# Three groups of VectorE work change places in the attention loop: the moments of the next input now stand ahead of the router's logits and the head variances

## The chip, the core and the metric

The kernel runs on one core of one Trainium2 chip. The metric is the device time of one execution in microseconds (us). In what follows TensorE is also called PE, VectorE DVE, ScalarE ACT, GpSimd POOL, and SyncE, whose queue issues most of the DMAs, SP. The weight loads of TensorE are shown as an engine of their own, PEld.

## The reference

The input has 32 sequences of 512 rows with 512 features each, and a context of the same shape. Two blocks follow each other:

```python
x = x + tanh(g_xattn) * mlstm(layernorm(x), ctx, ctx)   # 8 heads of 64, gates from [q, k, v]
x = x + tanh(g_ffn) * moe(layernorm(x))                 # 8 experts, each takes its n_tok/8 best rows
```

The first is an attention with exponential gates: the scores q·k are weighted with a decay matrix that comes from running sums of log-sigmoid gates, the row sums normalize the result, and each head's 64 outputs are normalized by their own mean and variance. The second computes a softmax over 8 router logits for each row, lets each expert choose its top rows, and runs a silu feed-forward layer on them.

## The kernel before, in words

The program has two phases. The attention phase takes 32 sequences (called b) in a software pipeline, and the expert phase follows it. The change lies in the attention phase.

Iteration i of the attention loop works on several sequences at once. With b1 = i-1, b2 = i-2 and so on, it takes in sequence i (the layer norm of x), turns q and k of sequence b1 and makes its gates, computes decays, scores and products of b2, finishes the heads of b3, adds the result to x and takes the moments of the new x for b4, turns its rows for the router in b5, and makes the router's probabilities of b6. There are 34 iterations (0 to 33) and a tail written by hand. Nothing plans at run time: each engine has its own instruction list, written out by a loop of Python in the order of the code, and executes it strictly in that order. Semaphores tie the lists together, so a waiting instruction holds all that stands behind it in the list of its engine.

The pieces of the DVE list that the change touches are these:

- `row_moments(x2 of b4)`, four `bn_stats` (L903) and four `bn_aggr` (L907) over 512 columns of the attention's result; it is not moved.
- `head_variances(b3)`, five small instructions on 128x32 elements (L944 to L949), the variance of each head's output, written into columns 0 to 31 of `vv`.
- `shifted_logits(b6)`, two small instructions (L921, L922) that read the router's logits from PSUM and write `lt`. The second gives the PSUM bank back (semaphore `td`).
- `row_moments(x of i)`, again L903 and L907, over the input that was loaded for iteration i. It waits for the semaphore of that load, `s_xl`.

All three are followed by `row_variances` (L953), which fills the last 8 columns of `vv` and lets ACT compute a first guess of the reciprocal roots of all 40 columns (L429, L431). Two refining steps on DVE (L84 to L86, L960) then release the semaphore `rr`, for which POOL waits (L233, it scales the heads of b3), and ACT (the layer norms).

The load of x for iteration i is issued by SP in iteration i (L285), after the load of the context for a later step (L281), and only when ACT has finished the second norm of sequence i-5 (L501, semaphore `xf2`), since that sequence lies in the buffer to be overwritten. `xs` has five such buffers. The first five loads are issued at the start.

PSUM bank T[0] is shared by several uses in a fixed turn. In an iteration with b6 alive the router's logits `lt` of b6 are followed there by the gates of b1. PE's `gates(b1)` (L698) begins with the wait that the previous use has been taken, which is the release by L922. What PE has behind it are `product(b2, 1)` (L794, L799), `shift_gates` (L706), decays (L749 to L760), `widths` (L768), scores (L738), and so on up to `chunk_state` of the next iteration (L777), after which the context's buffer is free.

Of the kernel before, what the change touches and what calls it, by code (L numbers as in the profile page):

```python
# [75 lines left out]
def spread(ap, axis, n):  # L76

    ap = ap.unsqueeze(axis)
    return ap.to_broadcast([n if i == axis else s for i, s in enumerate(ap.shape)])
# [9 lines left out]
def attention(nc, io, NB, dram, sm_all, tg, consts, stored, plan):  # L89
# [6 lines left out]
    with ExitStack() as ctx:  # L96
# [60 lines left out]
        def live(b):  # L157
            return 0 <= b < NB
# [44 lines left out]
        def filled(eng, kind, b, k):  # L203

            wait_filled(eng, kind, b, k)
            return bank[kind, b, k]
# [9 lines left out]
        def wait_x2(eng, b):  # L216

            eng.wait_ge(s["x2"], b + 1)
            if b == NB - 1:
                eng.wait_ge(s["x2v"], 1)  # L220
# [27 lines left out]
        with nc.Block() as block:  # L248
# [632 lines left out]
            def _(dve):  # L881
# [18 lines left out]
                def row_moments(src, which):  # L900

                    for j in range(TILES):
                        dve.bn_stats(st[:, which, j, :], src[:, j, :]).then_inc(s["dchain"], 1)  # L903
                    step.line.n += TILES
                    dve.wait_ge(s["dchain"], step.line.n)
                    for j in range(TILES):
                        ins = dve.bn_aggr(mv[:, which, j, :], st[:, which, j, :])  # L907
                    return ins

                def head_sums(b):  # L910

                    dve.wait_ge(s_cd[b % VBUF], 16 * (b // VBUF + 1))
                    if b >= 1:
                        dve.wait_ge(s["vc"], b)
                    dve.tensor_reduce(hs[:, :], kraw[:, b % VBUF, :, :].rearrange("p j (h d) -> p (j h) d", d=DH), AX.X, ALU.add).then_inc(s["hs"], 1)

                def shifted_logits(b):

                    t = filled(dve, "lt", b, 0)
                    l3 = t[:, 0:P].rearrange("p (j n) -> p j n", n=QD)[:, :, 0:NEXP]  # L920
                    step(dve.tensor_reduce(mx[:, :], l3, AX.X, ALU.max))  # L921
                    dve.tensor_tensor(lt[:, :, :], l3, spread(mx[:, :], 2, NEXP), ALU.subtract).then_inc(s["td"], 1)  # L922
# [8 lines left out]
                def square_sums(b, p):  # L931

                    g = PAIRS * b + p
                    dve.wait_ge(s["sq"], g + 1)
                    dve.tensor_reduce(ssq[:, :].rearrange("p (j h) -> p j h", h=HEADS)[:, :, 2 * p:2 * p + 2],
                                      sq[:, g % 2, :, :].rearrange("p j (a d) -> p j a d", d=DH), AX.X, ALU.add).then_inc(s["sr"], 1)

                def head_variances(b):

                    n = nsb[:, b % 2, :, :, :].rearrange("p j h w -> p (j h) w")[:, :, DH:DH + 1]  # L940
                    low_bound = tm[:, b % 2, 1, :, :].rearrange("p j h -> p (j h)").unsqueeze(2)
                    t = top[:, :].unsqueeze(2)
                    dve.wait_ge(s["sq"], PAIRS * (b + 1))
                    step(dve.tensor_tensor(t, n, low_bound, ALU.max))  # L944
                    step(dve.scalar_tensor_tensor(out=t, in0=n, scalar=-1.0, in1=t, op0=ALU.mult, op1=ALU.max))
                    step(dve.tensor_scalar(top[:, :], top[:, :], NORM_EPS, 1e18, ALU.add, ALU.min))
                    step(dve.scalar_tensor_tensor(out=top[:, :], in0=top[:, :], scalar=LN_EPS, in1=top[:, :], op0=ALU.mult, op1=ALU.mult))
                    dve.wait_ge(s["sr"], PAIRS * (b + 1))
                    step(dve.scalar_tensor_tensor(out=vv[:, 0:N1], in0=ssq[:, :], scalar=1.0 / DH, in1=top[:, :], op0=ALU.mult, op1=ALU.add))  # L949

                def row_variances(i):

                    dve.tensor_scalar(vv[:, N1:N1 + 2 * TILES], mv[:, :, :, :].rearrange("p a j v -> p (a j) v")[:, :, 1], LN_EPS, None, ALU.add)\  # L953
                        .then_inc(s["lnv"], 1)
# [55 lines left out]
                def weighted_scores(b, p):  # L1010

                    g = PAIRS * b + p
                    dve.wait_ge(s["qk"], g + 1)
                    dve.wait_ge(s["dd"], g + 1)
                    for par in range(2):
                        c = C[:, 2 * (g % CRING) + par, :]
                        dve.scalar_tensor_tensor(out=c, in0=QK[:, par, :], scalar=DH ** -0.5, in1=c, op0=ALU.mult, op1=ALU.mult)\  # L1017
                           .then_inc(s["cc"], 1)

                def weighted_queries(b, p):  # L1020

                    g = PAIRS * b + p
                    t = filled(dve, "qw", b, p)
                    if g >= 2:
                        dve.wait_ge(s["af"], g - 1)
                    dve.scalar_tensor_tensor(out=qw[:, g % 2, :], in0=qT[:, b % 2, p, P:SEQ], scalar=DH ** -0.5,
                                             in1=t[:, 0:SEQ - P], op0=ALU.mult, op1=ALU.mult).then_inc(s["td"], 1)

                def chunk_states(b):

                    wait_taken(dve, "st", b, 0)
                    for j in range(1, TILES - 1):
                        t = filled(dve, "st", b, j)
                        for c in range(PAIRS):
                            ins = dve.scalar_tensor_tensor(out=S[:, j, c, :], in0=S[:, j - 1, c, :], scalar=gb[:, j - 1, c:c + 1],  # L1035
                                                           in1=t[:, c * VW:(c + 1) * VW], op0=ALU.mult, op1=ALU.add)
                        ins.then_inc(s["td"], 1)
                        wait_taken(dve, "st", b, j)
# [47 lines left out]
                for i in range(NB + 2):  # L1086
                    b1, b2, b3, b4, b6 = i - 1, i - 2, i - 3, i - 4, i - 6

                    if live(b2):
                        weighted_scores(b2, 0)  # L1090
                    if live(b3):
                        square_sums(b3, 1)
                    if live(b2):
                        weighted_queries(b2, 0)
                    if live(b3):
                        square_sums(b3, 2)
                    if live(b1):
                        head_sums(b1)
                    if live(b2):
                        chunk_states(b2)  # L1100
                    if live(b3):
                        square_sums(b3, 3)

                    if live(b2):
                        weighted_queries(b2, 1)
                        weighted_scores(b2, 1)
                    if live(b4):
                        wait_x2(dve, b4)
                        step(row_moments(xs[:, b4 % XBUF, :, :], 1))
                    if live(b3):  # L1110
                        head_variances(b3)
                    if live(b6):
                        shifted_logits(b6)
                    if live(i):
                        dve.wait_ge(s_xl[i % XBUF], 16 * (i // XBUF + 1))
                        step(row_moments(xs[:, i % XBUF, :, :], 0))
                    row_variances(i)
                    if live(b2):
                        weighted_queries(b2, 2)
                    reciprocal_roots(i)  # L1120

                    if live(b2):
                        weighted_scores(b2, 2)
                    if live(b1):
                        gate_runs(b1)
                    if live(b2):
                        weighted_queries(b2, 3)
                    if live(b1):
                        gate_peaks(b1)
                    if live(b2):  # L1130
                        weighted_scores(b2, 3)
                    if live(b1):
                        inner_factors(b1)
                    if live(b2):
                        square_sums(b2, 0)
                    if live(b6):
                        probabilities(b6)
                    if live(b1):
                        turned_gates(b1)
# [692 lines left out]
```

## Time and profile before

| what | value |
|---|---|
| median of 3 runs | 3074.24 us (3072.38 to 3076.78) |
| the profiled execution's own time | 3074.24 us |
| its span in the trace | 3072.5 us |
| PE busy over the span | 2964.4 us (96%) |
| DVE busy over the span | 1832.6 us (60%) |
| ACT busy | 1138.2 us (37%) |
| POOL busy | 1057.8 us (34%) |

The span is the time between the first and the last instruction in the trace, and the profiled execution's own time is 1.7 us longer. The shares are averages over two phases that differ: the attention phase ends at about 1008 us, and the expert phase, in which mostly PE works, fills the rest. In a timeline the columns are the start in us, the duration in us, the engine, the line, the operation and its output and inputs, how many instructions were merged in one row, and in brackets the idle time of the engine ahead of it with what ended it.

### The profile page before, as it was taken

Reading aid. Unit: us, or ns where it says so; the run is one execution under the profiler, and the core shown is the slowest. Engines: PE = TensorE matmul, PEld = TensorE weight load, DVE = VectorE, ACT = ScalarE, POOL = GpSimd, SP = SyncE. Lnnn points to the kernel's source line nnn. Section 1 sums busy time; section 2 is a strip of 40 time slices with the busy share of each in tenths; the row PEclk is TensorE's granted clock in tenths of the full one; section 3 lists DMA queues with packets and bytes.
Section 4 is the critical chain, followed back from the end, with each engine's and each line's share of the span. In section 5 each row is a group of like instructions: output and inputs, shape, how many; then the busy total and the mean of one; then the engine's idle time right before and its main releaser. Section 6 shows DMA issues by size and latency. Waiting matters only on the chain.

```text
span 3072.5 us, 60746 instructions
## 1 busy us (share of the span) xinstructions
PE 2964.4 (96%) x24708; PEld 2398.2 (78%) x24708; DVE 1832.6 (60%) x5124; ACT 1138.2 (37%) x2025; POOL 1057.8 (34%) x1028
## 2 busy tenths in 40 slices
PE   6999999999997599999999999999999999999998
PEld 5888888888886477777777777787787777778886
DVE  6999998999998645354454444445435444444322
ACT  5778787877886311121121121122112112112110
POOL 4767687777766211111112111121112111121111
PEclk9999999999998799999999999999999999999999
DMA  3243434434342422231242131232123214222121
GB/s 129 84 166 113 167 135 144 158 121 167 130 149 104 137 42 35 37 99 31 44 100 47 37 79 34 37 95 62 31 37 88 45 31 110 37 49 58 35 37 23
DMA packets 140062, 250.68 MB, mean 82 GB/s; under 512 B 31457, under 2 KB 31457, under 8 KB 139785
## 3 DMA queue, kind: packets, MB, share of 16 engines
q1 hardware_dynamic: 105784, 170.80, 16.5%
q0 software_dynamic: 28672, 67.65, 12.5%
q10 hardware_dynamic: 5328, 8.36, 0.9%
q8 instruction: 196, 3.21, 0.4%
q14 instruction: 82, 0.66, 0.1%
HBM read 137.23 MB, written 101.19 MB: 78 GB/s over the span
## 4 chain that ended last, share of the span: by engine, by line
PE 63%; DMA 2%; DVE 1%; issue 0%; ACT 0%; POOL 0%; ACTq 0%; DVEq 0%; POOLq 0%
PE DN L1710 31%; PE UP L1684 29%; PE TT L1657 2%; DMA w_raw<-in_L_ffn_W_down 2%; DVE c_hit L1380 0%; DVE down_lo L1246 0%; PE c_bank L1373 0%; ACT z L1629 0%; PE c_bank L1357 0%; DVE c_hit L1401 0%; DVE c_within L1396 0%; ACT down_hi L1240 0%; POOL out_x L1604 0%; DVE mid_lo L1742 0%; DVE c_gained L1433 0%
## 5 line engine op out<-in xcount | busy, mean ns | idle before, releaser
L1604 POOL DMA_INDIRECT out_x<-y,slots x128 | 202.0, 1578 | 1640.5 <-DVE y L1764 1640.5
L1710 PE MATMUL DN<-down_hi,mid_hi 128*128 128x512 f32 x1408 | 579.2, 411 | 0.0
L1629 ACT ACTIVATE z<-UP,bup 128x512 f32<-128x512 f32 (+1 forms) x352 | 240.8, 686 | 853.8 <-PE UP L1684 836.9
L1684 PE MATMUL UP<-xT_hi,up_hi 128*128 128x512 f32 (+1 forms) x1408 | 553.1, 393 | 1.9 <-DVE xT_lo L1721 0.9
L1684 PE MATMUL UP<-xT_hi,up_lo 128*128 128x512 f32 (+1 forms) x1408 | 554.8, 394 | 0.0
L1684 PE MATMUL UP<-xT_lo,up_hi 128*128 128x512 f32 (+1 forms) x1408 | 551.3, 392 | 0.0
L1710 PE MATMUL DN<-down_hi,mid_lo 128*128 128x512 f32 x1280 | 505.1, 395 | 0.0
L1710 PE MATMUL DN<-down_lo,mid_hi 128*128 128x512 f32 x1280 | 504.9, 394 | 0.0
L1740 DVE CAST mid_hi<-z 128x512 fp32r<-128x512 f32 (+1 forms) x352 | 151.1, 429 | 484.3 <-ACT z L1629 484.3
L1613 ACT ACTIVATE xT_hi<-TT 128x512 fp32r<-128x512 f32 x126 | 75.1, 597 | 702.9 <-PE TT L1657 682.9
L1684 PEld LDWEIGHTS UP<-xT_hi,up_hi 128*128 128x128 f32 (+1 forms) x1408 | 259.8, 185 | 68.5 <-ACT z L1629 4.5
L1684 PEld LDWEIGHTS UP<-xT_lo,up_hi 128*128 128x128 f32 (+1 forms) x1408 | 259.3, 184 | 66.7
L1684 PEld LDWEIGHTS UP<-xT_hi,up_lo 128*128 128x128 f32 (+1 forms) x1408 | 259.6, 184 | 65.3
L1710 PEld LDWEIGHTS DN<-down_hi,mid_hi 128*128 128x128 f32 x1408 | 265.6, 189 | 51.9
L1710 PEld LDWEIGHTS DN<-down_hi,mid_lo 128*128 128x128 f32 x1280 | 240.0, 187 | 58.7
L1762 DVE TENSOR_TENSOR y<-DN,bdn 128x512 f32<-128x512 f32 x128 | 88.5, 692 | 330.5 <-PE DN L1710 326.1
L1710 PEld LDWEIGHTS DN<-down_lo,mid_hi 128*128 128x128 f32 x1280 | 241.1, 188 | 46.0
L1742 DVE TENSOR_TENSOR mid_lo<-z,mid_hi 128x512 fp32r<-128x512 f32 (+1 forms) x352 | 244.3, 694 | 12.1
L233 POOL TENSOR_TENSOR nsb<-nsb,rr 128x512 f32<-128x512 f32 x125 | 127.0, 1048 | 225.2 <-DVE nn L960 225.2
L1017 DVE SCALAR_TENSOR_TENSOR C<-QK,C 128x512 f32<-128x512 f32 x256 | 164.7, 685 | 8.5 <-PE QK L738 6.5
L903 DVE BATCH_NORM_STATS2 st<-xs 128x6 f32<-128x512 f32 x248 | 152.9, 679 | 14.4 <-DMA xs<-in_x 14.0
L738 PE MATMUL QK<-qT,kT 64*128 64x128 f32 x2048 | 147.3, 283 | 14.7 <-DVE S L1035 13.6
(263 smaller groups left out, 5005.3 us busy)
## 6 DMA issues: line engine op xcount, KB each, us to landing
xs<-in_x SPq DMA_DIRECT2D x32, 1024.0 KB, 8.3
kraw<-in_ctx SPq DMA_DIRECT2D x32, 1024.0 KB, 5.7
out_x<-xs SPq DMA_DIRECT2D x32, 1024.0 KB, 12.7
rows_scratch<-xfb SPq DMA_DIRECT2D x32, 1024.0 KB, 10.8
w_raw<-in_L_ffn_W_down SPq DMA_DIRECT2D x40, 512.0 KB, 4.4
w_raw<-in_L_ffn_W_up SPq DMA_DIRECT2D x16, 682.5 KB, 4.1
mid_hi<-mid_hi ACTq DMA_DIRECT2D x32, 86.0 KB
mid_lo<-mid_hi ACTq DMA_DIRECT2D x32, 84.0 KB
```

The costliest lines, as they stand in the source:

```text
L233: ins = eng.tensor_tensor(n, n, spread(scale[:, j, :], 2, DH), ALU.mult)
L738: mm = pe.matmul(QK[:, par, jj], kT[r, b % 2, p, jj], qT[r, b % 2, p, jj], start=True, stop=True)
L903: dve.bn_stats(st[:, which, j, :], src[:, j, :]).then_inc(s["dchain"], 1)
L1017: dve.scalar_tensor_tensor(out=c, in0=QK[:, par, :], scalar=DH ** -0.5, in1=c, op0=ALU.mult, op1=ALU.mult)\
L1604: pool.indirect_dma_start(out_rows, bass.IndirectOffsetOnAxis(ap=slots[:, m:m + 1], axis=0), y[:, t, :], None, compute_op=ALU.add).then_in ...
L1613: act.activation(xT[0][:, c, :], turned(n, c)[:, :], ACT.Copy).then_inc(s["thi"], 1)
L1629: act.activation(z[0:r, k % 2, :], UP[k % 3][0:r, :], ACT.Silu, bias=bup[0:r, e // 2, f:f + 1]).then_inc(s["z"], 1)
L1684: mm = pe.matmul(UP[k % 3][0:r, :], weights.up[wa][:, c, f * P:f * P + r], xT[xa][:, c, :], start=first, stop=(c == CH - 1 and wa == 1))
L1710: mm = pe.matmul(DN[m % 2][:, :], lhs, rhs, start=first, stop=(f == FCH - 1 and lhs is parts[-1][0]))
L1740: dve.tensor_copy(mid[0][0:r, f, :], z[0:r, k % 2, :]).then_inc(s["hi"], 1)
L1742: dve.tensor_tensor(mid[1][0:r, f, :], z[0:r, k % 2, :], mid[0][0:r, f, :].bitcast(FP32), ALU.subtract)\
L1762: dve.tensor_tensor(y[:, t, :], DN[m % 2][:, :], bdn[:, e % 2, :], ALU.add).then_inc(s["yp"], 1)
```

## The change

The order of three calls in the DVE list is turned round within each iteration. No instruction is added or removed, and the lists of PE, ACT, POOL and SP are the same as before.

```diff
                     if live(b4):
                         wait_x2(dve, b4)
                         step(row_moments(xs[:, b4 % XBUF, :, :], 1))
-                    if live(b3):
-                        head_variances(b3)
-                    if live(b6):
-                        shifted_logits(b6)
                     if live(i):
                         dve.wait_ge(s_xl[i % XBUF], 16 * (i // XBUF + 1))
                         step(row_moments(xs[:, i % XBUF, :, :], 0))
+                    if live(b6):
+                        shifted_logits(b6)
+                    if live(b3):
+                        head_variances(b3)
                     row_variances(i)
```

The list of DVE in a middle iteration before, from the last weighted scores of the first half to the variances of the rows (the first pair L903 and L907 is that of b4, the second that of sequence i):

```order
L1017 SCALAR_TENSOR_TENSOR C<-QK,C 128x512 x2
L903 BN_STATS st<-xs 128x6 x4
L907 BN_AGGR mv<-st 128x2 x4
L944 TENSOR_TENSOR top<-nsb,tm 128x32
L945 SCALAR_TENSOR_TENSOR top<-nsb,top 128x32
L946 TENSOR_SCALAR top<-top 128x32
L947 SCALAR_TENSOR_TENSOR top<-top 128x32
L949 SCALAR_TENSOR_TENSOR vv<-ssq,top 128x32
L921 TENSOR_REDUCE mx<-T 128x4
L922 TENSOR_TENSOR lt<-T,mx 128x32
L903 BN_STATS st<-xs 128x6 x4
L907 BN_AGGR mv<-st 128x2 x4
```

The same place of DVE's list now:

```order
L1017 SCALAR_TENSOR_TENSOR C<-QK,C 128x512 x2
L903 BN_STATS st<-xs 128x6 x4
L907 BN_AGGR mv<-st 128x2 x4
L903 BN_STATS st<-xs 128x6 x4
L907 BN_AGGR mv<-st 128x2 x4
L921 TENSOR_REDUCE mx<-T 128x4
L922 TENSOR_TENSOR lt<-T,mx 128x32
L944 TENSOR_TENSOR top<-nsb,tm 128x32
L945 SCALAR_TENSOR_TENSOR top<-nsb,top 128x32
L946 TENSOR_SCALAR top<-top 128x32
L947 SCALAR_TENSOR_TENSOR top<-top 128x32
L949 SCALAR_TENSOR_TENSOR vv<-ssq,top 128x32
```

The second pair L903 and L907, with its wait for the load, has moved up by seven instructions, and L921, L922 come after it instead of ahead of it; the five instructions of the head variances now stand last, right ahead of L953.

PE's list is unchanged at the place that depends on L922, the gates of b1 in bank T[0] (`qT`, `kT` are the turned q and k, `gW` the gate weights), which stand behind the scores of pair 2:

```order
L768 MATMUL T<-inner,selP 128x384
L738 MATMUL QK<-qT,kT 128x128 x8
L698 MATMUL T<-qT,gW 32x128 x4
L698 MATMUL T<-kT,gW 32x128 x4
```

Nothing moved here; the first L698 is the instruction that carries the wait for L922.

## Rows read from the trace of the kernel before

**Rows 1.** From the page: busy time, and DVE over 40 slices.
```profile
PE 2964.4 (96%) x24708; PEld 2398.2 (78%) x24708; DVE 1832.6 (60%) x5124; ACT 1138.2 (37%) x2025; POOL 1057.8 (34%) x1028
DVE  6999998999998645354454444445435444444322
```

**Rows 2.** Stretches: length, busy us (instructions) of each engine, clock, DMA share, GB/s.
```profile
752.14:781.30 29.16, 28.79 (x490) 24.54 (x488) 27.21 (x78) 23.61 (x47) 21.78 (x23) 1.00 0.43 147
...
336.52:367.49 30.97, 29.50 (x493) 24.96 (x492) 27.94 (x79) 23.79 (x48) 22.16 (x23) 1.00 0.43 139
...
127.69:899.17 771.48, 754.44 (x12666) 641.23 (x12662) 711.15 (x1996) 613.17 (x1196) 566.57 (x573) 1.00 0.42 144
```

**Rows 3.** Waits of DVE, 127.69 to 928 us: total, times, longest.
```profile
DVE st L903 <- DMA xs<-in_x: 10.1, 13, 2.2
DVE qw L1026 <- PE T L768: 7.0, 20, 0.4
DVE rise L1052 <- PE T L706: 5.3, 12, 1.4
```

**Rows 4.** Timeline of DVE around the moved pieces, one iteration.
```profile
755.73 2.46 DVE L903 BATCH_NORM_STATS2 st<-xs 128x6 f32<-128x512 f32 x4
...
758.64 0.21 DVE L944 TENSOR_TENSOR top<-nsb,tm 128x32 f32<-128x32 f32 x1
...
759.80 0.19 DVE L921 TENSOR_REDUCE mx<-T 128x4 f32<-128x32 f32 x1
760.02 0.19 DVE L922 TENSOR_TENSOR lt<-T,mx 128x32 f32<-128x32 f32 x1
760.13 2.46 DVE L903 BATCH_NORM_STATS2 st<-xs 128x6 f32<-128x512 f32 x4
...
763.04 0.17 DVE L953 TENSOR_SCALAR vv<-mv 128x8 f32<-128x8 f32 x1
...
764.49 0.17 DVE L960 SCALAR_TENSOR_TENSOR nn<-mv,rr 128x8 f32<-128x8 f32 x1
```

**Rows 5.** Timeline of SP's queue, the same iteration and the next.
```profile
752.14 0.37 SPq L285 DMA_DIRECT2D xs<-in_x  x1
...
780.36 0.37 SPq L281 DMA_DIRECT2D kraw<-in_ctx  x1
781.30 0.37 SPq L285 DMA_DIRECT2D xs<-in_x  x1
```

**Rows 6.** Line L285, the loads of x, with the time from issue to landing.
```profile
L285 SPq DMA_DIRECT2D xs<-in_x x27: 368/373/1105, 127.7 to 899.2; - x27
DMA to landing us min/median/max: 7.7/8.2/9.9
```

**Rows 7.** Line L281, the loads of the context: issue to landing.
```profile
DMA to landing us min/median/max: 5.3/5.6/7.3
```

**Rows 8.** Timeline of DVE where it waited for the load.
```profile
346.34 2.47 DVE L903 BATCH_NORM_STATS2 st<-xs 128x6 f32<-128x512 f32 x4 [1.51 <-DMA xs<-in_x]
```

**Rows 9.** Timeline of all engines, from the gates to the next load.
```profile
761.18 1.16 PE L738 MATMUL QK<-qT,kT 64*128 64x128 f32 x16
762.27 0.43 PE L698 MATMUL T<-qT,gW 128*32 128x128 f32 x8
...
764.80 4.05 POOL L233 TENSOR_TENSOR nsb<-nsb,rr 128x512 f32<-128x512 f32 x4 [6.79 <-DVE nn L960]
...
766.63 0.29 DVE L1052 TENSOR_TENSOR rise<-T,cs 128x128 f32<-128x128 f32 x1 [0.29 <-PE T L706]
...
767.42 0.16 DVE L1055 TENSOR_TENSOR ends<-T,own 128x4 f32<-128x4 f32 x1
...
767.74 0.29 PE L713 MATMUL T<-ends,later 128*128 128x8 f32 x2
...
767.94 0.56 DVE L1026 SCALAR_TENSOR_TENSOR qw<-qT,T 128x384 f32<-128x384 f32 x1 [0.36 <-PE T L768]
...
779.72 1.51 ACT L501 ACTIVATE xfb<-xs,nn,rr 128x512 f32<-128x512 f32 x2
```

**Rows 10.** Stretches around a fall of the clock, and the iteration of the other.
```profile
172.00:174.00 2.00, 0.82 (x8) 0.36 (x5) 1.90 (x6) 2.00 (x4) 2.00 (x3) 1.00 0.02 4
...
176.00:178.00 2.00, 2.00 (x40) 1.61 (x32) 1.93 (x6) 0.65 (x2) 1.84 (x4) 0.50 0.00 0
...
513.40:545.30 31.90, 30.80 (x490) 26.13 (x488) 27.43 (x78) 23.73 (x47) 22.38 (x24) 0.95 0.38 134
```

## The prediction

> **What bounds the kernel now.** I read the page's busy times first, since they say which engines can matter. PE is busy 96% of the span and DVE 60%, but DVE's slices stand at 9 in the first third, the attention phase, and at about 4 behind it [rows 1]. The change touches only that phase, so I asked for its stretches next. The loads of x that are issued inside the loop are 27 (iterations 5 to 31) [rows 6]; from the first issue to the last, 26 periods later, pass 771.48 us, that is 29.67 us for an iteration [rows 2]. An undisturbed iteration takes 29.16 us, of which PE is busy 28.79 and DVE 27.21, with the small gaps between dependent instructions not counted [rows 2]. So two engines are full together, and whatever holds either of them by a microsecond lengthens the iteration.
>
> The third view is the list of DVE's waits. The longest in total is the one of L903 for the load of x: 10.1 us in 13 of the 27 iterations [rows 3]. In half of the iterations the load already lands after DVE is ready for it. That makes the place of this wait in DVE's list the question of the case, and the distance from issue to need its measure. In the undisturbed iteration the load is issued at 752.14 [rows 5] and DVE begins to read it at 760.13 [rows 4], 7.99 us later and without a wait. The load needs 7.7 us at least, 8.2 in the median and 9.9 at most [rows 6]. The margin is about nothing.
>
> **The change part by part.** (1) The work is the same. No duration changes, the moved pieces are all followed by the same waits of DVE on itself, and the other four lists are untouched.
>
> (2) What stood ahead of the wait for the load and covered it is taken away. From L944 to the second L903 pass 760.13 - 758.64 = 1.49 us [rows 4]: 1.16 for the five instructions of the head variances and 0.33 for the two of the logits. DVE now reaches the wait 7.99 - 1.49 = 6.50 us after the issue, 1.2 us ahead of the fastest load of the 27. So the wait stands in every iteration. Its mean follows from the landings: at 7.99 the load was late by 10.1/27 = 0.37 us on average [rows 3], so it lands at about 7.99 + 0.37 = 8.36 us (between the median and the maximum of [rows 6]; call it L), and the wait becomes 8.36 - 6.50 = 1.86 us.
>
> (3) The 1.49 us that were done before the landing are now done behind it, and two releases come later. The bank of the logits was given back at 760.21, when PE was still at its scores (761.18), and the gates began at 762.27 without a wait [rows 4, 9]. Now it comes 2.91 us (L903 to the instruction behind the aggregation, 758.64 - 755.73) plus 0.41 (L921's start to L922's end) behind the landing, 3.32 us. PE then starts some 0.16 us later (L1055's end at 767.58 to L713 at 767.74 [rows 9]): at L + 3.48 behind the issue, 11.84 us, where it used to start at 10.13. PE stands still for about 1.7 us, and all that is queued behind the gates on PE with it: products, shift, decays, widths and the turns of the next iteration. The other release is `rr`: landing + 2.91 + 1.49 + 1.62 (L953's start to L960's end, 764.66 - 763.04 [rows 4]) = 6.02 us instead of 4.53. POOL (L233) waits for it already, for 6.79 us [rows 9], and has no more cover. ACT has its exponential of the logits ahead of the first guess of the roots; it finds L922 done 1.1 us ahead of L953, so it fits in and costs nothing.
>
> (4) Does the lost time come back? It would if the load were issued by something that runs on meanwhile. It is not. SP issues it when ACT's second norm ends, 779.72 + 1.51 = 781.23 against 781.30 [rows 5, 9], and that norm stands behind the turns that PE makes of the next q and k. So the load closes a ring: landing, moments, gates or `rr`, PE and DVE work, turns, norm, issue, landing. Its length is the new iteration. By PE it is 3.48 + (781.30 - 762.27 = 19.03, PE full over that stretch) + L = 22.51 + L. By `rr` and DVE it is 6.02 + (781.30 - 764.66 = 16.64) + L = 22.66 + L, but DVE has two waits for PE in it, 0.29 and 0.36 [rows 9], which go where PE comes relatively earlier, so this branch can shrink to 22.01 + L. I take PE's, the middle one. A row supports the ring: before, it was 4.53 + 16.64 + L = 21.17 + L, and where DVE waited 1.51 us for a load that landed after 9.82 us (346.34 - 336.52 [rows 8]) it gives 30.99 us, and the trace shows 30.97 [rows 2].
>
> With L = 8.36 the new iteration is 30.87 us. Disturbances that have nothing to do with the load stay: 29.67 - 29.16 - 0.37 = 0.14 us. The difference is 30.87 + 0.14 - 29.67 = 1.34 us, times 27 iterations = 36.2 us.
>
> (5) Iterations 3 and 4 have the new order, but their loads were issued at the start, and 32 and 33 load no x. There head variances and logits change places; either is ready, or late by no more than its 1.16 us. I count 0, with 2 us on either side. The expert phase only starts later.
>
> The profiled execution took 3074.24 us (span 3072.5 and 1.7 around it), which is the median of the runs too. The forecast is 3074.24 + 36.2 = 3110 us. The unknown sizes are L, which can be as short as 8.2 when the median rules (27 x 0.16 = 4 us less), PE's part (22.01 + L: 13 us less; 22.66 + L: 4 us more). That makes the likeliest case's own range 3092 to 3119.
>
> The price rests on how long the load takes, which is 7.7 us at least [rows 6]. The context's load, issued 0.94 us ahead of it, lands after 5.3 to 7.3 us [rows 5, 7], so two loads of 1 MB are under way together. The Trainium skill, "DMA: Bandwidth & Descriptors", section "Bandwidth", lists 6.15 us of DMA time for a transfer of 1 MB; by that figure the data would be there when DVE comes, and the change would cost nothing (rival C). The trace disagrees for this load, with its 7.7 us, and the measurement decides.
>
> **The rivals.** A: everything passes as if DVE alone counted, with no wait given back: the wait grows by its whole cover, 1.49 us in each of 27 iterations, 40 us, with up to 45 if jitter that was hidden behind PE's work now shows. 3114 to 3119 us. For it: DVE's 27.21 busy plus its gaps fill the iteration. Against it: the 0.65 us of waits behind PE. This lies so near the forecast that only the place of the waits tells them apart.
>
> B, on the other side: not slower. The mechanism is that the load comes within DVE's 6.50 us, through an earlier issue, because DVE's waits for PE behind the logits (7.0 and 5.3 us in total [rows 3]) vanish. Its place is the segment from `rr` to the norm L501. If all of them went and the load landed in time, the time would be 3074 - 12 = 3062 us. It decides at a landing of 6.5 us behind the issue; the smallest of 27 is 7.7 [rows 6], and no wait inside the ring moves the landing relative to the issue.
>
> C: no change, within 0.2% (6 us, about what a measurement of this kernel can tell from no change): 3074 to 3080 us. Either the load of x lands as early as the context's load does, 5.3 to 7.3 us behind its issue [rows 7], mostly ahead of DVE's 6.50; or the loss hides, which needs a spare 1.3 us of PE in each iteration, where PE has 29.16 - 28.79 = 0.37 [rows 2]. Against the first stands the shortest of 27 landings, 7.7 us [rows 6].
>
> D: PE's new standstill lowers its clock. Ahead of one fall PE was busy 0.82 of 2 us, and then ran at 0.50, that is 1.2 instead of 2.4 GHz; another fall made an iteration 31.90 us long, 2.74 more than 29.16 [rows 10]. PE will now stand still for about as long in each iteration. If a fall follows in a third of them, 9 x 2.74 = 25 us come on top: 3135 us; in each of them 74 us: 3184 us. Against it: the two iterations with falls are 2 of 27, and the wait of 1.51 us left the clock at 1.00 [rows 2, 8]. The Trainium skill, "TensorE: Matmul & The Clock Gate", section "HAM oscillation — how this bites in real kernels", warns that an engine which waits for DMA in every round of its loop restarts slow in each round; by that rule it would be the 3184 us.
>
> **How the numbers follow.** The forecast's case gets 0.55, A 0.20, B 0.03, C 0.05, D 0.17, most of it with few falls. The predicted time is 3110. The range goes from 3090, under the shortest ring, to 3134, which holds A and D with up to nine falls; what is left out is B, C and D's rest, and some of the errors of my sizes. Faster by over 0.2% is B alone, 0.03; within 0.2% is C, 0.05; slower are the rest, 0.92.
>
> **What would show it.** In the changed kernel's waits, L903 for the load of x should stand at about 50 us (27 x 1.86) in all 27 iterations. PE's first gates matmul (L698) should show a new wait for L922, some 45 us (26 x 1.7; in iteration 5 no logits are alive), and the waits of DVE for L706 and L768 should shrink. The load's landing should stay at 8.2 to 8.4 us, and the distance between its issues go to about 30.9 us in quiet iterations and 31.0 on average. The expert phase should be as long as before. The forecast is wrong if issues stay 29.7 us apart, if landing falls under 7.5 us, or if the granted clock falls in many iterations.

## The result: slower by 1.7%, 51 us where 36 were forecast

| | before | changed |
|---|---|---|
| median of the timed runs | 3075.51 us (4 runs) | 3129.19 us (3122.72 to 3139.05, 4 runs) |
| ratio | | 1.0167, 95% interval 1.0144 to 1.019 |
| the profiled execution's own time | 3074.24 us | 3132.29 us |
| its span | 3072.5 us | 3130.5 us |

The ratio is worth 51 us (44 to 58). The measured time lies inside the forecast's range of 3090 to 3134 us; the 36 us that were forecast lie under the interval. The profiled execution is 58 us over the one of before, so its trace holds a little more loss than a typical run.

The stretches of the changed kernel answer to [rows 2]. Columns: stretch, length, busy us (instructions) of PE, PEld, DVE, ACT and POOL, clock, DMA share, GB/s.

```profile
127.80:950.98 823.18, 765.11 (x12666) 650.26 (x12662) 706.03 (x1997) 617.40 (x1196) 567.68 (x574) 0.98 0.40 135
509.21:539.71 30.50, 28.86 (x490) 24.54 (x488) 27.19 (x79) 23.73 (x47) 21.78 (x23) 1.00 0.41 140
413.77:448.14 34.37, 30.44 (x490) 25.92 (x488) 27.21 (x78) 23.84 (x47) 21.84 (x23) 0.95 0.37 125
```

The first row is again 26 iterations: 823.18 us, 31.66 each, where they were 29.67. DVE is busy for about as long as before in them (706 us, 711 before). The second is a quiet iteration, and the third the longest. The attention phase carries nearly all of the difference. The first instruction of the expert phase on POOL (L1338) starts at 1008.3 us before and here at

```profile
L1338 POOL MEMSET c_ahead<- x1: 205/205/205, 1065.0 to 1065.0; 128x128 f32 x1
```

which is 56.7 of the 58.0 us by which the spans differ.

The waits, DVE's first, then PE's (total, times, longest), answer to [rows 3]:

```profile
DVE st L903 <- DMA xs<-in_x: 61.2, 27, 3.9
DVE qw L1026 <- PE T L768: 9.2, 26, 0.4
DVE cs L1047 <- ACT low L523: 7.9, 9, 1.4
...
PE T L698 <- DVE lt L922: 49.4, 26, 3.5
```

The wait for the load now stands in all 27 iterations, and PE waits for L922 in the 26 that have logits. In the quiet iteration, the timeline of DVE and then of SP and PE (start, duration, as before) answers to [rows 4, 5, 9]:

```profile
512.86 2.46 DVE L903 BATCH_NORM_STATS2 st<-xs 128x6 f32<-128x512 f32 x4
515.36 0.38 DVE L907 BATCH_NORM_AGGREGATE mv<-st 128x2 f32<-128x6 f32 x4
517.27 2.48 DVE L903 BATCH_NORM_STATS2 st<-xs 128x6 f32<-128x512 f32 x4 [1.53 <-DMA xs<-in_x]
...
520.42 0.19 DVE L922 TENSOR_TENSOR lt<-T,mx 128x32 f32<-128x32 f32 x1
...
509.21 0.37 SPq L285 DMA_DIRECT2D xs<-in_x  x1
539.71 0.37 SPq L285 DMA_DIRECT2D xs<-in_x  x1
...
520.67 0.42 PE L698 MATMUL T<-qT,gW 128*32 128x128 f32 x8 [1.20 <-DVE lt L922]
```

The load was issued at 509.21 and read at 517.27, 8.06 us later; the gates began 3.40 us behind that and the next load was issued 19.04 us behind the gates. The ring of the prediction had 3.48 and 19.03.

### The profile page after: what moved, and what is told of

It reads as the page before. It is cut to its first block, busy times and chain, and to the rows that moved or that the text cites. A ratio compares the mean times of both kernels' runs of the same rounds, so it can differ in the third digit from the quotient of the medians.

```text
span 3130.5 us, 60744 instructions
## 1 busy us (share of the span) xinstructions
PE 2979.0 (95%) x24708; PEld 2410.0 (77%) x24708; DVE 1826.1 (58%) x5124; ACT 1142.9 (37%) x2025; POOL 1057.4 (34%) x1028
## 3 DMA queue, kind: packets, MB, share of 16 engines
q10 hardware_dynamic: 5328, 8.36, 0.8%
## 4 chain that ended last, share of the span: by engine, by line
PE 64%; DVE 1%; issue 0%; DMA 0%; POOL 0%; ACT 0%; DVEq 0%; POOLq 0%; ACTq 0%
PE UP L1684 31%; PE DN L1710 31%; PE TT L1657 2%; DVE c_hit L1380 0%; DMA w_raw<-in_L_ffn_W_down 0%; PE c_bank L1373 0%; PE c_bank L1357 0%; DVE c_hit L1401 0%; DVE c_within L1396 0%; POOL out_x L1604 0%; DVE c_gained L1433 0%; DVE c_begun L1395 0%; PE TT L1666 0%; ACT z L1629 0%; PE DN L1666 0%
## 5 line engine op out<-in xcount | busy, mean ns | idle before, releaser
L903 DVE BATCH_NORM_STATS2 st<-xs 128x6 f32<-128x512 f32 x248 | 153.0, 679 | 65.3 <-DMA xs<-in_x 65.2
```

## The experiments

All times are given as the ratio to the kernel before, timed in alternation on the same chip. An iteration is named by its number i and runs from one issue of the load of x to the next, so a trace shows 26 of them (5 to 30) and the start of the 27th. A fall of the clock is an iteration with a granted clock of 0.95 or less in its stretch; the changed kernel has 9 of them, the kernel before 2. `...` marks lines that are left out.

**Only the logits behind the moments of x.** Against the changed kernel:

```diff
+                    if live(b3):
+                        head_variances(b3)
                     if live(i):
                         dve.wait_ge(s_xl[i % XBUF], 16 * (i // XBUF + 1))
                         step(row_moments(xs[:, i % XBUF, :, :], 0))
                     if live(b6):
                         shifted_logits(b6)
-                    if live(b3):
-                        head_variances(b3)
```

> Only the logits stand behind the moments of x; the head variances are ahead of the load's wait as before. Theory G (the ring closes through the gates on PE, which wait for L922): DVE reaches the wait 7.66 us after the issue, the wait is small (about 0.8 us a time, 22 us in total), but L922 still ends 3.3 us behind the landing, so PE's wait for it and the iteration of 22.5 us + landing stay as in the changed kernel: 45 to 55 us slower than before, with several falls of the clock. Rival R (the ring closes through rr, DVE alone counts): the iteration grows by 0.33 us only, 9 us slower than before.

Measured 3117.69 us, ratio 1.012 (1.0096 to 1.0143): 37 us slower than before (30 to 44). Its waits and one iteration:

```profile
DVE st L903 <- DMA xs<-in_x: 19.0, 23, 1.8
...
PE T L698 <- DVE lt L922: 39.7, 26, 2.6
...
502.65:533.11 30.46, 28.85 (x489) 24.54 (x488) 27.41 (x78) 23.66 (x47) 21.81 (x23) 1.00 0.43 141
```

DVE waits a third as long for the load as in the changed kernel, and still most of the loss is here: that iteration, with a landing at 8.0 us, is as long as the changed kernel's with the same landing (30.50). The late release of the logits' bank is enough by itself; rival R, with its 9 us, falls as the only way. The total lies 8 us under my expectation. This trace had its landing at 8.1 us in the median, the changed kernel's at 8.5, and 6 falls of the clock where that had 9.

**Only the head variances behind the moments of x.** Against the changed kernel:

```diff
+                    if live(b6):
+                        shifted_logits(b6)
                     if live(i):
                         dve.wait_ge(s_xl[i % XBUF], 16 * (i // XBUF + 1))
                         step(row_moments(xs[:, i % XBUF, :, :], 0))
-                    if live(b6):
-                        shifted_logits(b6)
                     if live(b3):
```

> Only the head variances stand behind the moments of x; the logits are ahead of the load's wait as before. Theory G: PE's gates find L922 done, no wait of L698, the granted clock as before; DVE waits about 1.6 us in each of 27 iterations (43 us), rr comes 1.16 us later behind the landing, of which 0.65 us can be given back by DVE's waits for PE: 14 to 31 us slower than before. Rival R: the full 1.16 us and more, about as slow as the changed kernel (over 40 us).

Measured 3122.93 us, ratio 1.0127 (1.0099 to 1.0155), 39 us slower (30 to 48), more than theory G allowed. A quiet iteration (landing 8.0 us), a disturbed one, and the waits:

```profile
505.65:535.64 29.99, 29.13 (x490) 24.60 (x488) 27.27 (x77) 23.42 (x47) 20.88 (x22) 1.00 0.41 143
699.07:733.18 34.11, 32.09 (x488) 27.04 (x488) 27.56 (x79) 23.41 (x47) 22.01 (x23) 0.90 0.36 126
...
DVE st L903 <- DMA xs<-in_x: 33.7, 27, 3.4
...
PE T L768 <- DVE rise L1052: 16.1, 22, 1.0
```

PE has no wait for L922 here. The quiet iterations are 21.97 us + landing, 0.5 us under the ring by the gates. With the mean landing of this trace, 8.55 us, they make (21.97 + 8.55 - 29.67) x 26 = 22 us. The rest is the clock: 14 of the 26 iterations have a fall, and these lie 1.5 to 3.5 us over 21.97 + landing, 29 us together (1.5 to 1.8 us where the granted clock is 0.95, 2.8 to 3.5 where it is 0.90). PE stands at L768 for DVE in most of them, up to 1.0 us, but no run tests what makes the clock fall here. The traced execution was the slowest of the four, so the median has less of this.

Theory G's "granted clock as before" missed. The total of 39 us lies at rival R's "over 40" within its interval, and R's way is at work in this kernel: the whole 1.16 us pass. Two iterations of the kernel before with a late landing and no fall (22 and 23) show it:

```profile
642.56 2.47 DVE L903 BATCH_NORM_STATS2 st<-xs 128x6 f32<-128x512 f32 x4 [1.08 <-DMA xs<-in_x]
672.84 2.47 DVE L903 BATCH_NORM_STATS2 st<-xs 128x6 f32<-128x512 f32 x4 [1.20 <-DMA xs<-in_x]
...
633.35:663.32 29.97, 29.11 (x490) 24.57 (x488) 27.38 (x78) 23.39 (x47) 21.60 (x23) 1.00 0.41 143
663.32:693.60 30.28, 29.11 (x490) 24.57 (x488) 27.58 (x79) 23.39 (x47) 21.77 (x23) 1.00 0.42 142
```

The first was read 642.56 - 633.35 = 9.21 us behind its issue, the second 9.52, and both periods are 20.76 us longer than that. 20.76 + 1.16 = 21.92, which is this kernel's 21.97. So both halves of the change cost, each by its own way, the logits by PE's gates and the head variances by `rr`, and they don't add up, as they wait for the same landing.

**The changed kernel, the load of x issued ahead of the context's.**

```diff
+                    if XBUF <= i < NB:
+                        sp.wait_ge(s_xst[i % XBUF], 16 * (i // XBUF))
+                        sp.wait_ge(s["xf2"], i - XBUF + 1)
+                        sp.dma_start(xs[:, i % XBUF, :, :], x_v[i]).then_inc(s_xl[i % XBUF], 16)
                     if VBUF <= i < NB:
...
-                    if XBUF <= i < NB:
-                        sp.wait_ge(s_xst[i % XBUF], 16 * (i // XBUF))
-                        sp.wait_ge(s["xf2"], i - XBUF + 1)
-                        sp.dma_start(xs[:, i % XBUF, :, :], x_v[i]).then_inc(s_xl[i % XBUF], 16)
```

> The changed kernel, with SP issuing the load of x ahead of that of the context. If the shared queues make the landing late, x alone lands in some 5.6 us (what the context's load took when it was first), DVE comes at 6.5 and the wait is gone: the time falls to that of the kernel before or 10 us under it. If the new order itself costs (the late logits on PE, whatever the load does), it stays 50 us over before. If the stores issued behind share as much, the landing is 7.7 us or more and the time 25 us over before.

Measured 3072.6 us, ratio 0.9978 (0.9966 to 0.999): the whole loss is gone with DVE's new order in place. The landing of x (L281 here) and of the context (L285 here), which changed places, against [rows 6, 7]:

```profile
L281 SPq DMA_DIRECT2D xs<-in_x x27: 367/373/373, 129.3 to 893.7; - x27
...
DMA to landing us min/median/max: 5.3/5.5/5.9
...
L285 SPq DMA_DIRECT2D kraw<-in_ctx x27: 373/453/768, 129.8 to 894.1; - x27
...
DMA to landing us min/median/max: 8.1/8.6/9.8
```

Each load is fast when it is the first of the pair and slow as the second. In a quiet iteration, whose load was issued at 484.36:

```profile
490.85 2.47 DVE L903 BATCH_NORM_STATS2 st<-xs 128x6 f32<-128x512 f32 x4
494.00 0.19 DVE L922 TENSOR_TENSOR lt<-T,mx 128x32 f32<-128x32 f32 x1
```

DVE comes at 6.5 us, finds x there, and has no wait for a load. L922 is done 9.8 us behind the issue, ahead of the gates at 10.1. The new order costs through the late landing. Whether it costs anything without it stays open: the next kernel, the old order with x first, is 5 us faster than this one, but the two intervals overlap.

**The kernel before, the load of x issued first.** The edit is the same on the kernel before.

> The kernel before, with SP issuing the load of x ahead of that of the context. If the landing falls to 5.6 us, all waits of L903 for the load go: 10 us faster than before, 15 if the falls of the clock go too. If the load of x isn't sped up by the order: no difference.

Measured 3067.97 us, ratio 0.996 (0.9943 to 0.9976): 12 us faster than before (7 to 18), as expected, and the best kernel of the study. Its landings are 5.2 to 5.8 us, and in its waits the line of L903 is gone; what DVE waits for is PE:

```profile
DVE rise L1052 <- PE T L706: 11.3, 27, 1.4
DVE qw L1026 <- PE T L768: 9.8, 27, 0.5
```

**The changed kernel with PE's standstill filled.**

```diff
                     if live(b1):
+                        if live(b6):
+                            pe.wait_ge(s["an"], PAIRS * b2 + 1)
+                            for _ in range(6):
+                                pe.matmul(A[:, 0, 0, :], ident[:, :], ident[:, :], start=True, stop=True, skip_group_check=True)
                         gates(b1)
```

> The changed kernel with six extra matmuls of 128x128 (identity by identity, into the bank A that the next product overwrites) ahead of the gates on PE from iteration 6 on, some 1.3 us of work in the 1.8 us in which PE waited for L922. They compute nothing that is used. If the falls of the granted clock come from that standstill, they go: iterations stay 22.5 us + landing, none of 33 us, and the time is 10 to 15 us under the changed kernel. If the falls have another cause, the time is that of the changed kernel or a little above.

Measured 3120.84 us, ratio 1.0143 (1.0126 to 1.016). The ratio lies 0.0024 under the changed kernel's, 7 us, which their intervals don't separate; the traces do. In the filled kernel (all lines behind L851 are numbered 4 higher) the stretch of iterations 6 to 30, and one with a late landing of 9.4 us, ahead of whose gates PE did the extra work:

```profile
161.45:945.41 783.96, 759.30 (x12478) 648.97 (x12476) 686.72 (x1925) 593.70 (x1151) 543.48 (x550) 1.00 0.41 137
662.94:694.87 31.93, 30.39 (x502) 25.96 (x500) 27.16 (x78) 23.73 (x47) 21.74 (x23) 1.00 0.39 134
...
673.12 1.60 PE L851 MATMUL A<-ident 128*128 128x128 f32 x12
675.84 0.43 PE L698 MATMUL T<-qT,gW 128*32 128x128 f32 x8 [1.12 <-DVE lt L926]
```

In the kernel with only the logits behind, which has the same ring, an iteration with the same landing of 9.4 us:

```profile
660.99:694.46 33.47, 30.41 (x490) 25.85 (x488) 27.42 (x79) 23.77 (x47) 22.03 (x24) 0.95 0.37 128
```

From iteration 6 on, where the extra work stands, no iteration falls, and with the same landing the one without a fall is 33.47 - 31.93 = 1.54 us shorter. 22.51 + 9.4 = 31.91 is what the ring says. So in this kernel the standstill makes the clock fall, and the fall costs 1.5 us. The six matmuls took 1.60 us, and in iterations with an early landing they delayed the gates by up to 1.1 us, which ate part of what they saved.

**The changed kernel, a product ahead of the gates on PE.**

```diff
-                    if live(b1):
-                        gates(b1)
                     if live(b2):
                         product(b2, 1)
+                    if live(b1):
+                        gates(b1)
```

> The changed kernel with product(b2, 1) ahead of the gates on PE, useful work of 2 us that is ready. The gates start at about 12.2 us behind the issue instead of 11.9, so the part of the ring by the gates shortens by some 2 us, and what is left is the part by rr and the DVE list, 22.0 us + landing as in the kernel with only the head variances behind. Theory of two parts: no wait of L698 for L922, no falls of the clock, 30.4 us an iteration: 20 to 30 us slower than before. If the gates' part was the only one: no slower than before.

Measured 3135.68 us, ratio 1.0193 (1.0174 to 1.0213), no faster than the changed kernel. Both of my expectations for it missed. PE waits for L922 only in 8 of the 26 iterations, with a landing of 9.0 us or more; its standstill moved behind the gates, and the clock fell in 5 of 26 iterations all the same:

```profile
PE T L706 <- ACT gsum L518: 16.2, 28, 0.6
PE T L768 <- DVE rise L1052: 14.1, 28, 0.6
```

Taking 2 us of products out of the way from the gates to the next load shortened it very little: the gates of one iteration start at 206.29 and the load is issued at 225.07, 18.78 us, against 19.04 in the changed kernel. So PE's list isn't the only way from the gates to the load. In that iteration ACT's chain of log-sigmoid and DVE's scan behind it (L1047, 0.22 us of wait for ACT) make a second that is nearly as long. Where the landing is late, as in iteration 22 with its 9.0 us, the scan follows DVE's own list without a wait, and the ring is the one by `rr`: five of the six iterations with a landing of 9.0 us or more and no fall take 22.3 to 22.4 us + landing, and 20.76 + 1.49 = 22.25. That is only 0.2 us under PE's 22.51, so there was little to gain.

**The same product moved in the kernel with x first.**

> The kernel before with the load of x issued first, and product(b2, 1) ahead of the gates on PE. Without the load's wait PE's own 28.8 us of work set the iteration of 29.15. If PE sets it alone, the reorder changes nothing against the kernel with the load first (10 us under before); if the gates' way over ACT to DVE's scan counts, it is 10 to 30 us slower than that.

Measured 3118.07 us, ratio 1.0137 (1.012 to 1.0153), some 54 us over the kernel with x first alone (1.0137 against 0.996), more than my second expectation of 10 to 30. Here no load is late (5.2 to 5.8 us) and PE has the same work, but the gates start later by one product, 11.9 us behind the issue instead of 10.1. The wait of DVE:

```profile
DVE cs L1047 <- ACT low L523: 58.4, 28, 3.9
...
520.33 0.42 DVE L1047 TENSOR_TENSOR_SCAN cs<-T,low 128x128 f32<-128x128 f32 x1 [1.97 <-ACT low L523]
```

A quiet iteration takes 30.67 us where it took 29.15: the later start of the gates lengthens it with no late load and no late logits in the matter, and the way from the gates to the next load, 18.76 us, now runs over ACT and DVE's scan.

## Why the prediction came out as it did

**The wait in front (2): right in kind.** Forecast 27 waits and 50 us; the trace has 27 and 61.2, and 7 of the 11 us more are the landing's (below). DVE came 6.5 us behind the issue as worked out.

**The ring (3, 4): right in length, to 0.1 us in quiet iterations.** These are iterations of the changed kernel; the landing is that of L285, the period the distance between two issues:

| iteration | landing, us | period, us | 22.51 + landing | clock |
|---|---|---|---|---|
| 27 | 7.7 | 30.23 | 30.21 | 1.00 |
| 17 | 8.0 | 30.50 | 30.51 | 1.00 |
| 10 | 8.5 | 31.05 | 31.01 | 1.00 |
| 12 | 9.0 | 31.93 | 31.51 | 1.00 |
| 20 | 8.9 | 32.95 | 31.41 | 0.95 |
| 23 | 9.5 | 33.59 | 32.01 | 0.95 |
| 14 | 10.3 | 34.37 | 32.81 | 0.95 |

Iteration 12 has 0.4 us more between gates and next load; so it has in the two other kernels with this ring, for a cause that isn't shown.

Why the length was right was only partly what I had said. I had named PE's list as the way from the gates to the next load. The two kernels with the product moved show two more ways of nearly the same length: over ACT and DVE's scan, about 18.8 us behind the gates beside PE's 19.0, and by `rr`, 22.3 us + landing in all beside 22.51. Choosing one of them made no difference to the forecast, but it made me expect a gain from a product ahead of the gates that wasn't there.

The row that I called a support of the ring agreed by luck. It is iteration 12 too, and 21.17 us + landing fits it to 0.02 us only with the 0.4 us that this iteration has for itself; iterations 22 and 23 of the same trace give 20.76. I had also said that DVE's waits for L706 and L768 would shrink. The one for L768 grew from 7.0 to 9.2 us.

**The landing: sized too small.** I took 8.36 us, close to the 8.39 that the 27 landings of the kernel before have as their mean. The view of the changed kernel's loads says 7.7/8.5/10.3 (min, median, max), and the mean of the 27 single landings is 8.63. 0.27 x 27 = 7 us. Why some loads land at 9 to 10 us isn't shown; the medians of these kernels with the context's load first go from 8.1 to 8.6, without a pattern I can name.

**The clock: left at zero in the forecast's sum, and this is the step that missed.** It stood as rival D with 0.17, and of the signs that I had named for a wrong forecast one came, that the granted clock falls in many iterations. In the trace 9 of 26 iterations have a fall, the third of them that D assumed. Eight of these are iterations with the full ring, and they lie 1.45 to 1.59 us over it, 12.4 us together; D's price of 2.74 us for a fall, taken from the single iteration of [rows 10], was too high. The same iteration in the kernel with x issued first had no fall and was long all the same:

```profile
510.91:541.23 30.32, 29.21 (x490) 24.83 (x488) 27.21 (x78) 23.72 (x47) 22.24 (x24) 1.00 0.41 141
```

In both kernels PE stands idle for 0.73 us ahead of L799 in it, without a releaser in the profile. Of the 2.74 us 31.90 - 30.32 = 1.58 are left for the fall.

The falls went with the length of the standstill: of the nine iterations up to 30 in which PE waited 2.0 us or more for L922 eight had one, and of the 16 with a shorter wait none. In the kernel with only the logits behind it is less sharp: five of six, and one fall behind a wait of 1.95 us. It isn't the only way to a fall either, as the kernel with only the head variances behind has 14 falls without any wait for L922. The Trainium skill ("TensorE: Matmul & The Clock Gate", section "HAM oscillation — how this bites in real kernels") tells of a matmul kernel whose TensorE waited for a DMA in every round of its loop and started each round slow. Here it did so in a third of the rounds.

**Together:** 36.2 + 7 + 12.4 = 56 us of the 58 in this execution. The timed runs have 51.

**Rivals.** A, with everything passing at 40 to 45 us, was near in size, but the split kernels and their periods show the gates' ring and the clock instead. B and C are excluded by the interval: no load landed ahead of DVE, and the loss didn't hide. The Trainium skill, "DMA: Bandwidth & Descriptors", section "Bandwidth", lists 6.15 us of DMA time for a transfer of 1 MB issued from GpSimd. Beside it, a load of x that is issued first landed after 5.2 to 5.9 us, and one that is issued second after 7.4 to 10.3; so C's condition, a landing ahead of 6.5 us, came true only when the order of the loads was changed, and then the loss was gone.

**The ends (5).** The expert phase differs by 58.0 - 56.7 = 1.3 us, as good as nothing. Between the last issue of L285 and the expert phase lie 56.7 - (823.18 - 771.48) = 5.0 us more than before, where the forecast had the 1.3 of iteration 31. In this iteration the load landed after 9.3 us (9.0 before), and PE then waited for L922 long enough for one more fall, which the count of 26 doesn't hold:

```profile
964.11 0.58 PE L698 MATMUL T<-qT,gW 128*32 128x128 f32 x8 [2.95 <-DVE lt L922]
950.98:983.00 32.02, 28.69 (x457) 24.69 (x459) 25.43 (x74) 21.96 (x44) 20.06 (x21) 0.95 0.40 134
```

## What to carry to other kernels

A wait for a load has a place in its engine's list, and what stands ahead of it is its cover. Measure from issue to need, compare it with the landings of all loads, not with their median alone, and look at what else was issued just before. When work is moved behind such a wait, follow what it releases: here the small subtraction that frees a bank was enough to lose 37 us. Ask also what a standstill does to the clock of the engine that stands still: here that was worth 12 us that the sum had at nothing. And if two loads are issued together, issue first the one that is needed first; that made the kernel 12 us faster than it was.

## What the runs showed that I had not expected

Two loads of 1 MB issued 0.5 to 1.3 us apart are not served evenly: the first lands after 5.2 to 7.3 us, the second after 7.4 to 10.3, whichever of the two it is. And the granted clock, which is 2.4 GHz at 1.00, fell in eight of nine iterations of the changed kernel in which PE had stood still for 2.0 us or more; each lost about 1.5 us, and 1.60 us of useless matmuls in the gap kept it at 1.00.
